# The combining stage of a two-layer transformer kernel: pairs of token tiles, one chain for two roots, V from the copy that q and k use

## The chip, the cores and the metric

The kernel runs on one core of a Trainium2 chip, as one program. The metric is the device time of an execution in microseconds (us), lower is better. An execution consists of the profiled span from the first to the last instruction and about 2 us around it.

## The reference

The kernel computes two transformer layers over 2048 tokens of 512 features in float32. In layer 0 an attention with 16 heads is followed by a mixture of 64 experts; in layer 1 a causal attention with 16 query heads and 4 key heads is followed by a ternary linear layer. Each half ends with a layer norm over the sum with its input. Cut to what the combining stage has to do:

```python
x = _layernorm(x + _L0_ffn_ref(x, ...))          # x2sum holds the sum; this norm is the combining stage's
q = (x @ Wq + bq).reshape(B, T, 16, 32)
k = (x @ Wk + bk).reshape(B, T, 4, 32)
v = (x @ Wv + bv).reshape(B, T, 4, 32)
xq = _apply_rope(q, cos, sin)                     # real * cos - imag * sin, real * sin + imag * cos, in bf16
xk = _apply_rope(k, cos, sin)
...
w_q = clip(round(weight / (mean(abs(weight)) + 1e-5)), -1, 1)   # for the last stage
```

## The kernel before

The program is a row of stages with a barrier between them: attention 0, routing, experts, combining (`combine`), attention 1, and the last stage (`finish`). Only `combine` changes. It reads the sum that the experts left in memory (`x2sum`), 16 tiles of 128 tokens by 512 features. For each tile it does these steps:

- SyncE (SP) loads the tile into one of four buffers `z`.
- VectorE (DVE) takes mean and variance (L1089, L1094, L1098). ScalarE (ACT) makes the square root (L1125). VectorE turns it into 1/root with one Newton step (L1102 to L1114) and scales the tile into `x2` (L1869), which SyncE stores.
- TensorE (PE) turns the tile (L1922) into the bank `ps_t`. ScalarE copies it twice: into `x2T` (L1958), for V, and into `xT_all` (L1959), for q and k.
- TensorE multiplies `x2T` by the V weights into the single bank `ps_v` (L1931), and VectorE adds the bias into `v` (L1877).

For each group of four tiles there are three items: two of q (16 matmul instructions each, since a float32 matmul of 512 columns is issued as two) and one of k (8). TensorE multiplies (L1944) into one of two banks `ps_ab`, ScalarE adds the bias (L1973), GpSimd (POOL) multiplies by the sine (L1831), VectorE by the cosine (L1889) and joins the two (L1894, L1895), and SyncE stores the result (L1807).

Beside that the stage prepares the last stage's weights: it sums their absolute values (L1850), has TensorE spread the sum (L1911), compares (L1858, L1859) and has TensorE make a row of products (L1915).

The order on each engine is written out by `pipeline`: a step for each tile, in which a stage with offset k works on the tile k steps back. The first 8 steps and the last 8 are written out, the 8 between run as a loop of two turns. The offsets are the numbers in these lines:

```python
pipeline(dve, [(2, normed), (4, values), (8, rotate), (0, quantise)], NT, LAG, 4)
pipeline(pe, [(0, quantise), (3, turn), (3, values), (6, products)], NT, LAG, 4)
pipeline(act, [(7, add_bias), (3, turn), (2, lambda n, b: norm.on_scalar(act, n))], NT, LAG, 4)
```

So in a step ScalarE first adds the bias of an item, then copies the turned tile, then makes the root of the next tile; VectorE scales a tile and then adds the bias of an earlier tile's V. TensorE's V matmuls wait until VectorE has read the V before (`v_read`), since there is one bank `ps_v`.

Of the kernel before, what the change touches and what calls it, by code (L numbers as in the profile page):

```python
# [23 lines left out]
P = 128  # L24
# [1042 lines left out]
class Norm:  # L1067


    OPS = 6  # L1070

    def __init__(self, ph, name):
        self.stats = ph.sb(f"{name}_stats", [P, 6])
        self.mv = ph.sb(f"{name}_mv", [P, 2])
        self.eps = ph.sb(f"{name}_eps", [P, 1])
        self.var = ph.sb(f"{name}_var", [P, 1])
        self.root = ph.sb(f"{name}_root", [P, 1])
        self.guess = ph.sb(f"{name}_guess", [P, 1])
        self.fix = ph.sb(f"{name}_fix", [P, 1])
        self.rstd = ph.sb(f"{name}_rstd", [P, 1])  # L1080
        self.seen = ph.sem(f"{name}_seen")
        self.step, self.mv_ready, self.root_ready = ph.sem(f"{name}_step"), ph.sem(f"{name}_mv"), ph.sem(f"{name}_root")

    def prepare(self, dve):
        dve.memset(self.eps[:], LN_EPS).then_inc(self.root_ready, 1)

    def moments(self, dve, z, n):

        dve.bn_stats(self.stats[:], z).then_inc(self.step, 1)  # L1089

    def aggregate(self, dve, n):
        dve.wait_ge(self.step, n * self.OPS + 1)
        dve.sem_inc(self.seen, 1)
        dve.bn_aggr(self.mv[:], self.stats[:]).then_inc(self.mv_ready, 1)  # L1094

    def variance(self, dve, n):
        dve.wait_ge(self.mv_ready, n + 1)
        dve.tensor_scalar(self.var[:], self.mv[:, 1:2], LN_EPS, None, ALU.add).then_inc(self.step, 1)  # L1098

    def guess_it(self, dve, n):  # L1100
        dve.wait_ge(self.root_ready, n + 2)
        dve.reciprocal(self.guess[:], self.root[:]).then_inc(self.step, 1)  # L1102

    def fix_it(self, dve, n):
        dve.wait_ge(self.step, n * self.OPS + 3)
        dve.scalar_tensor_tensor(self.fix[:], self.guess[:], self.var[:], self.guess[:], ALU.mult, ALU.mult).then_inc(self.step, 1)

    def halve(self, dve, n):
        dve.wait_ge(self.step, n * self.OPS + 4)
        dve.tensor_scalar(self.fix[:], self.fix[:], -0.5, 1.5, ALU.mult, ALU.add).then_inc(self.step, 1)  # L1110
# [17 lines left out]
def norms_on_vector(dve, *norms):  # L1128

    for norm, z, n in norms:  # L1130
        norm.moments(dve, z, n)
# [1186 lines left out]
```

## Time and profile before

| | us |
|---|---|
| median of 3 runs | 2845.23 (2842.13 to 2848.63) |
| the profiled execution | 2838.34 |
| its span | 2836.5 |
| TensorE busy in the span | 2476.9 (87%) |
| VectorE, ScalarE, GpSimd busy | 1749.0, 1189.7, 1643.3 |
| granted TensorE clock, mean of the span | 0.946 of full speed |

Busy is the time in which an engine worked on an instruction, waits left out. The granted clock is the mean share of full speed that the chip gave TensorE.

### The profile page before, as it was taken

Reading aid. Unit: us, or ns where it says so; the run is one execution under the profiler, and the core shown is the slowest. Engines: PE = TensorE matmul, PEld = TensorE weight load, DVE = VectorE, ACT = ScalarE, POOL = GpSimd, SP = SyncE. Lnnn points to the kernel's source line nnn. Section 1 sums busy time; section 2 is a strip of 40 time slices with the busy share of each in tenths; the row PEclk is TensorE's granted clock in tenths of the full one; section 3 lists DMA queues with packets and bytes.
Section 4 is the critical chain, followed back from the end, with each engine's and each line's share of the span. In section 5 each row is a group of like instructions: output and inputs, shape, how many; then the busy total and the mean of one; then the engine's idle time right before and its main releaser. Section 6 shows DMA issues by size and latency. Waiting matters only on the chain. (4 is left out here: it accounts for less than half of the span.)

```text
span 2836.5 us, 42643 instructions
## 1 busy us (share of the span) xinstructions
PE 2476.9 (87%) x16082; PEld 1272.7 (45%) x16082; DVE 1749.0 (62%) x2631; ACT 1189.7 (42%) x1557; POOL 1643.3 (58%) x711
## 2 busy tenths in 40 slices
PE   8899999999999999695999999995665788888888
PEld 3344444444444443254777777773332222222234
DVE  5777777666677764088444444443434887787557
ACT  1105555555555555342233333332111355566633
POOL 1007989888999899620456665553014367457743
PEclk9999999999999999898999999997787799999998
DMA  6523345344443434552899999996311000000032
GB/s 220 194 65 75 82 90 123 83 90 108 112 94 79 97 84 88 122 169 77 230 257 243 250 245 241 246 249 156 116 49 37 27 5 9 20 16 5 9 102 88
DMA packets 160680, 330.07 MB, mean 116 GB/s; under 512 B 19728, under 2 KB 72592, under 8 KB 151056
## 3 DMA queue, kind: packets, MB, share of 16 engines
q0 software_dynamic: 39696, 145.77, 24.2%
q1 hardware_dynamic: 120832, 182.17, 19.9%
q8 instruction: 107, 1.75, 0.3%
q14 instruction: 45, 0.37, 0.0%
HBM read 180.30 MB, written 79.17 MB: 91 GB/s over the span
## 5 line engine op out<-in xcount | busy, mean ns | idle before, releaser
L677 DVE TENSOR_REDUCE at_top<-at_pair 128x2 f32<-128x1024 f32 x512 | 622.3, 1220 | 268.9 <-PE at_pair L511 268.8
L369 POOL TENSOR_TENSOR at_acc<-at_acc,at_prob 128x2048 f32<-128x2048 f32 x155 | 721.2, 4653 | 99.9 <-DMA at_prob<-at_prob 74.4
L615 ACT ACTIVATE at_prob<-at_pair 128x1024 f32<-128x1024 f32 x512 | 523.0, 1026 | 487.6 <-PE at_pair L533 469.4
L533 PE MATMUL at_pair<-at_q,at_k 64*128 64x512 f32 x2048 | 415.4, 485 | 0.0
L1005 DVE TENSOR_REDUCE at_top<-at_pair 128x2 f32<-128x1024 f32 (+3 forms) x320 | 329.6, 1059 | 114.2 <-PE at_pair L895 58.2
L981 ACT ACTIVATE at_prob<-at_pair 128x1024 f32<-128x1024 f32 (+3 forms) x320 | 281.2, 896 | 215.3 <-PE at_pair L882 113.4
L511 PE MATMUL at_pair<-at_k,at_q 64*128 64x512 f32 x2048 | 342.6, 416 | 11.8 <-issue 8.2
L1609 PE MATMUL ex_ps_g<-ex_xeT,ex_gu 128*128 128x256 f32 x1536 | 344.4, 381 | 0.0
L1579 POOL DMA_INDIRECT mid_x2sum<-ex_y,ex_to x128 | 206.5, 1613 | 210.5 <-issue 167.1
L1609 PEld LDWEIGHTS ex_ps_g<-ex_xeT,ex_gu 128*128 128x128 f32 x1536 | 288.8, 191 | 37.1
L547 PE MATMUL at_ps_v<-at_prob,v 128*32 128x512 f32 x2048 | 272.8, 605 | 2.4 <-ACT at_both L621 2.4
L511 PEld LDWEIGHTS at_pair<-at_k,at_q 64*128 64x128 f32 x2048 | 174.6, 185 | 132.9 <-ACT at_prob L615 79.3
L813 POOL TENSOR_TENSOR at_acc<-at_acc,at_prob 128x2048 f32<-128x2048 f32 x48 | 217.7, 4534 | 26.6 <-ACT at_prob L981 22.0
L530 PE MATMUL at_pair<-at_shift,at_ones 64*128 64x512 bf16 x1024 | 199.9, 387 | 19.1 <-DVE at_neg L694 11.6
L533 PEld LDWEIGHTS at_pair<-at_q,at_k 64*128 64x128 f32 x2048 | 200.3, 192 | 13.1
L530 PEld LDWEIGHTS at_pair<-at_shift,at_ones 64*128 64x128 bf16 x1024 | 49.1, 93 | 313.4 <-issue 235.5
L1566 POOL DMA_INDIRECT ex_xe<-mid_x,ex_at x128 | 147.9, 1156 | 53.8 <-issue 37.9
L895 PE MATMUL at_pair<-at_k,at_q 64*128 64x512 bf16 (+3 forms) x640 | 119.4, 377 | 59.5 <-DVE at_q L773 21.1
L366 POOL TENSOR_TENSOR at_acc<-at_prob 128x2048 f32<-128x2048 f32 x16 | 73.6, 4601 | 150.3 <-ACT at_prob L615 150.3
L931 PE MATMUL at_ps_v<-at_prob,v 128*32 128x512 f32 (+3 forms) x1280 | 156.8, 563 | 4.3 <-ACT at_raw L988 4.3
L1676 DVE TENSOR_TENSOR ex_hid<-ex_silu,ex_ps_g 128x256 f32<-128x256 f32 x64 | 26.9, 421 | 200.3 <-ACT ex_silu L1634 200.3
L917 PE MATMUL at_pair<-at_q,at_k 64*128 64x512 bf16 (+3 forms) x640 | 116.8, 366 | 30.7 <-DVE at_top L1005 22.9
(239 smaller groups left out, 3246.3 us busy)
## 6 DMA issues: line engine op xcount, KB each, us to landing
at_prob<-at_prob POOLq DMA_DIRECT2D x65, 1024.0 KB, 7.4
ex_gu<-in_gate_up SPq DMA_DIRECT2D x64, 768.0 KB, 6.2
mid_qk<-at_k SPq DMA_DIRECT2D x64, 256.0 KB
ex_dn<-in_down SPq DMA_DIRECT2D x64, 256.0 KB, 4.3
at_k<-mid_qk SPq DMA_DIRECT2D x8, 1024.0 KB, 9.3
at_q<-mid_qk SPq DMA_DIRECT2D x32, 256.0 KB, 6.4
at_q<-mid_qk SPq DMA_DIRECT2D x128, 64.0 KB, 5.5
mid_ctx<-at_ctx SPq DMA_DIRECT2D x32, 256.0 KB, 2.3
```

The source lines that it names most:

```text
L369: pool.tensor_tensor(acc[u % 2][:], acc[u % 2][:], prob[s % NP][:], ALU.add).then_inc(pool_done, 1)
L511: mm = pe.matmul(bank("top", n)[:, r, :], q[u % 3][p][o][at, j * P:(j + 1) * P], k[g % 2][p][at, part * QC:(part + 1) * QC], start=(o == 0 ...
L530: pe.matmul(to[:, r, :], ones2[at, :], shift[u % 2][p][at, :], start=True, stop=False)
L533: mm = pe.matmul(to[:, r, :], k[g % 2][p][at, kt * P:(kt + 1) * P], q[u % 3][p][o][at, :], start=False, stop=(o == 1))
L547: mm = pe.matmul(ps_v[h * D:(h + 1) * D, :], v_sb[:, kt, d:d + D], prob[s % NP][:, h, :], start=(s == first), stop=(s == last), skip_group ...
L615: act.activation(prob[s % NP][:, 2 * p:2 * p + 2, :], bank("score", 2 * s + p)[:], ACT.Exp, scale=D ** -0.5).then_inc(exp_done, 1)
L677: dve.reduce_max(top[u % 2][:, 2 * p:2 * p + 2, j, part], bank("top", n)[:], AX).then_inc(top_done, 1)
L813: pool.tensor_tensor(acc[u % 2][:], acc[u % 2][:], prob[s % NP][:], ALU.add).then_inc(pool_done, 1)
L981: act.activation(prob[s % NP][:, 2 * p:2 * p + 2, lo:], bank("score", 2 * s + p)[:, :, lo:], ACT.Exp).then_inc(exp_done, 1)
L1005: dve.reduce_max(top[u % 2][:, 2 * p:2 * p + 2, j, part], bank("top", n)[:, :, 0:plan.keys(n)], AX).then_inc(top_done, 1)
L1579: pool.indirect_dma_start(t["x2sum"], bass.IndirectOffsetOnAxis(ap=to[b][:, c:c + 1], axis=0), y[b][:, c, :], None, compute_op=ALU.add).th ...
L1609: mm = pe.matmul(ps_g[b][:, n, :], gu[b][:, k, lo:hi], xeT[b][:, k, :], start=(k == 0), stop=(k == HC - 1))
```

## The change

`combine` is written anew in rounds. A round r takes a pair of tiles, 2r and 2r+1, and there are 8 rounds of pairs and up to 4 steps more for what trails. Nothing is looped any more. The class `Norm` is gone; what stands in its place is code like the routing stage's.

- The two tiles of a pair share one chain of small operations: variances, roots and factors are 128x2 arrays. VectorE takes the moments and makes a factor and an offset; the scaling itself (`x2 = z * rstd + offset`) is done by ScalarE.
- The turned tile is copied once, into `xT_all`, and V reads it from there (`x2T` is gone). There are two banks `ps_t`, and `ps_v` holds a pair.
- The items stand beside the pairs by `items(r)`: from round 2 on an even round has the two q items of a group, an odd round its k item. TensorE makes the first item ahead of V and the second behind it.
- There are 8 buffers `z`, 4 of `x2` and 2 for the sine product, which therefore no longer waits for the rotation before it. Four z are loaded ahead of the weights, and the rope table `cs` after eight z. The rotation of an item stands on VectorE a round after its product.

The diff, cut to its core:

```diff
--- before.py
+++ after.py
...
+    NR = NT // 2
+    QUANT_OPS = 10
 
     ITEM = [((0, 2 * P), P, (0, 2)), ((P, 3 * P), P, (1, 3)), ((0,), KR, None)]
+
+    def items(r):
+
+        g, odd = r // 2 - 1, r % 2
+        if not 0 <= g < NQ:
+            return []
+        return [g * ITEMS + 2] if odd else [g * ITEMS, g * ITEMS + 1]
...
-        z = [ph.sb(f"z{b}", [P, H]) for b in range(4)]
-        x2 = [ph.sb(f"x2{b}", [P, H]) for b in range(2)]
-        x2T = ph.sb("x2T", [P, HC, P])
+        z = [ph.sb(f"z{b}", [P, H]) for b in range(8)]
...
-        by_sin = ph.sb("by_sin", [P, 2, QC])
+        by_sin = [ph.sb(f"by_sin{b}", [P, 2, QC]) for b in range(2)]
...
-        norm = Norm(ph, "norm")
-        ps_t = ph.ps("ps_t", [P, HC, P])
-        ps_v = ph.ps("ps_v", [P, VD])
...
+                def load(n):
+                    if n >= 8:
+                        sp.wait_ge(x2_ready, n - 7)
+                    sp.dma_start(z[n % 8][:], token_tile(t["x2sum"], n)).then_inc(z_in[n % 8], 16)
+
+                def store(n):
+                    sp.wait_ge(x2_ready, n + 1)
+                    sp.dma_start(token_tile(t["x2"], n), x2[n % 4][:]).then_inc(x2_out[n % 4], 16)
...
+                for r in range(NR + 4):
+                    if r < NR:
+                        store(2 * r)
+                        store(2 * r + 1)
+                    for n in range(8 + 2 * r, min(10 + 2 * r, NT)):
+                        load(n)
...
-                def normed(n, b):
-                    dve.wait_ge(z_in[b], (n // 4 if isinstance(n, int) else (n - b) // 4) * 16 + 16)
-                    dve.wait_ge(x2_out[b % 2], visits(n, b % 2) * 16 + 16)
-                    norm.on_vector(dve, z[b][:], n)
-                    dve.tensor_scalar(x2[b % 2][:], z[b][:], norm.mv[:, 0:1], norm.rstd[:], ALU.subtract, ALU.mult).then_inc(x2_ready, 1)
-                    dve.wait_ge(x2_ready, n + 1)
-                    dve.sem_inc(z_used, 1)
...
-                pipeline(dve, [(2, normed), (4, values), (8, rotate), (0, quantise)], NT, LAG, 4)
...
+                def values(r):
+                    if r >= 1:
+                        pe.wait_ge(v_read, r)
+                    for b in range(2):
+                        n = 2 * r + b
+                        pe.wait_ge(t_read, n + 1)
+                        for c in range(HC):
+                            mm = pe.matmul(ps_v[:, b, :], xT_all[:, c, n * P:(n + 1) * P], wv[:, c, :], start=(c == 0), stop=(c == HC - 1))
+                    mm.then_inc(v_full, 1)
...
+                for r in range(NR + 2):
...
+                    if r < NR:
+                        turn(2 * r)
+                        turn(2 * r + 1)
+                    if r == 0:
                         pe.wait_ge(w_in, 32)
-                    pe.wait_ge(t_read, 2 * n + 4)
-                    pe.wait_ge(v_read, n + 1)
-                    for c in range(HC):
-                        mm = pe.matmul(ps_v[:], x2T[:, c, :], wv[:, c, :], start=(c == 0), stop=(c == HC - 1))
-                    mm.then_inc(v_full, 1)
-
...
-                pipeline(pe, [(0, quantise), (3, turn), (3, values), (6, products)], NT, LAG, 4)
+                    for i in items(r)[0:1]:
+                        product(i)
+                    if r < NR:
+                        values(r)
+                    for i in items(r)[1:2]:
+                        product(i)
...
+                def normed(r):
+                    act.wait_ge(var_ready, r + 1)
+                    act.activation(root[:], var[:], ACT.Sqrt).then_inc(root_ready, 1)
+                    act.wait_ge(rstd_ready, r + 1)
+                    for b in range(2):
...
+                        act.activation(x2[n % 4][:], z[n % 8][:], ACT.Identity, scale=rstd[r % 2][:, b:b + 1],
+                                       bias=offset[r % 2][:, b:b + 1]).then_inc(x2_ready, 1)
...
+                def turn(n):
                     act.wait_ge(t_full, n + 1)
-                    act.wait_ge(v_full, n + 1)
-                    act.activation(x2T[:], ps_t[:], ACT.Copy).then_inc(t_read, 1)
-                    act.activation(xT_all[:, :, ds(n * P, P)], ps_t[:], ACT.Copy).then_inc(t_read, 1)
...
-                pipeline(act, [(7, add_bias), (3, turn), (2, lambda n, b: norm.on_scalar(act, n))], NT, LAG, 4)
...
+                normed(0)
+                for r in range(NR + 2):
+                    if r < NR:
+                        turn(2 * r)
+                        turn(2 * r + 1)
+                    if r + 1 < NR:
+                        normed(r + 1)
+                    if r == 2:
+                        act.wait_ge(rope_in, 64)
+                    for i in items(r):
+                        add_bias(i)
+
...
+                def moments(r):
+                    for b in range(2):
+                        n = 2 * r + b
+                        dve.wait_ge(z_in[n % 8], 16 * (n // 8 + 1))
+                        v = c.mark(dve.bn_stats(stats[b][:], z[n % 8][:]))
+                    dve.wait_ge(step, v)
+                    for b in range(2):
+                        v = c.mark(dve.bn_aggr(mv[:, b, :], stats[b][:]))
+                    dve.wait_ge(step, v)
+                    dve.tensor_scalar(var[:], mv[:, :, 1], LN_EPS, None, ALU.add).then_inc(var_ready, 1)
+
+                def scales(r):
+                    dve.wait_ge(root_ready, r + 1)
+                    done(dve.reciprocal(guess[:], root[:]))
+                    done(dve.scalar_tensor_tensor(fix[:], guess[:], -0.5, guess[:], ALU.mult, ALU.mult))
+                    done(dve.tensor_tensor(fix[:], fix[:], var[:], ALU.mult))
+                    done(dve.scalar_tensor_tensor(rstd[r % 2][:], fix[:], 1.5, guess[:], ALU.add, ALU.mult))
+                    dve.scalar_tensor_tensor(offset[r % 2][:], mv[:, :, 0], -1.0, rstd[r % 2][:], ALU.mult, ALU.mult).then_inc(rstd_ready, 1)
+                    dve.wait_ge(rstd_ready, r + 1)
+
+                def values(r):
+                    dve.wait_ge(v_full, r + 1)
+                    dve.tensor_tensor(v_sb[:, 2 * r:2 * r + 2, :], ps_v[:], bv[:].unsqueeze(1).to_broadcast([P, 2, VD]), ALU.add).then_inc(v_read, 1)
...
+                moments(0)
+                scales(0)
+                for r in range(NR + 3):
+                    if r + 1 < NR:
+                        moments(r + 1)
+                    if 1 <= r <= NR:
+                        if r == 1:
+                            dve.wait_ge(w_in, 32)
+                        values(r - 1)
+                    if r + 1 < NR:
+                        scales(r + 1)
+                    if r == 3:
+                        dve.wait_ge(cs_in, 16)
+                    for i in items(r - 1):
+                        rotate(i)
+                    quantise(r)
```

How the order of instructions moves is shown at three places. The first is TensorE from the fourth turned tile to the second q item before, and rounds 2 to 4 after. In the names `cb_ps_t` is the bank of the turned tile, `cb_ps_v` that of V and `cb_ps_ab` that of an item. Before:

```order
L1922 MATMUL cb_ps_t<-cb_ident,cb_x 128x128 x4
L1931 MATMUL cb_ps_v<-cb_wv,cb_x2T 128x128 x4
L1944 MATMUL cb_ps_ab<-cb_xT_all,cb_wq 128x512 x8
L1915 MATMUL cb_ps_r<-last_wt,cb_beta_row 128x512 x4
L1922 MATMUL cb_ps_t<-cb_ident,cb_x 128x128 x4
L1931 MATMUL cb_ps_v<-cb_wv,cb_x2T 128x128 x4
L1944 MATMUL cb_ps_ab<-cb_xT_all,cb_wq 128x512 x8
```

After:

```order
L1770 MATMUL cb_ps_t<-cb_ident,cb_x 128x128 x8
L1791 MATMUL cb_ps_ab<-cb_xT_all,cb_wq 128x512 x8
L1780 MATMUL cb_ps_v<-cb_wv,cb_xT_all 128x128 x8
L1791 MATMUL cb_ps_ab<-cb_xT_all,cb_wq 128x512 x8
L1770 MATMUL cb_ps_t<-cb_ident,cb_x 128x128 x8
L1791 MATMUL cb_ps_ab<-cb_xT_all,cb_wk 128x512 x4
L1780 MATMUL cb_ps_v<-cb_wv,cb_xT_all 128x128 x8
L1770 MATMUL cb_ps_t<-cb_ident,cb_x 128x128 x8
L1791 MATMUL cb_ps_ab<-cb_xT_all,cb_wq 128x512 x8
L1780 MATMUL cb_ps_v<-cb_wv,cb_xT_all 128x128 x8
```

Before, each tile's turn is followed at once by its V and then by an item. Now a pair is turned, an item comes next, V of the pair follows, and in even rounds a second item.

The second place is ScalarE at the first item of q before, and rounds 2 and 3 after. `cb_norm_root` and `cb_root` are the square roots, `cb_ab` the item with its bias, `cb_x` the scaled tile. Before:

```order
L1125 ACTIVATE cb_norm_root<-cb_norm_mv,cb_norm_eps 128x1
L1973 ACTIVATE cb_ab<-cb_ps_ab,cb_bq 128x512 x2
L1958 ACTIVATE cb_x2T<-cb_ps_t 128x512
L1959 ACTIVATE cb_xT_all<-cb_ps_t 128x4x128
L1125 ACTIVATE cb_norm_root<-cb_norm_mv,cb_norm_eps 128x1
```

After:

```order
L1836 ACTIVATE cb_xT_all<-cb_ps_t 128x4x128 x2
L1824 ACTIVATE cb_root<-cb_var 128x2
L1831 ACTIVATE cb_x<-cb_z,cb_offset,cb_rstd 128x512 x2
L1850 ACTIVATE cb_ab<-cb_ps_ab,cb_bq 128x512 x4
L1836 ACTIVATE cb_xT_all<-cb_ps_t 128x4x128 x2
L1824 ACTIVATE cb_root<-cb_var 128x2
L1831 ACTIVATE cb_x<-cb_z,cb_offset,cb_rstd 128x512 x2
L1850 ACTIVATE cb_ab<-cb_ps_ab,cb_bk 64x512 x2
```

The root stood behind the bias and two copies of one tile. Now the bias adds stand behind the root and the scaling of the next pair, and one copy for each tile is left.

The third place is VectorE, before from one tile's moments to the bias add on an earlier tile's V, and after from the rotation of the second q item in round 3 to the start of the next pair's root chain. `cb_rot` is the rotated item, `cb_mass` the sum of absolute weights, `v` the V with its bias. Before:

```order
L1089 BN_STATS cb_norm_stats<-cb_z 128x6
L1094 BN_AGGR cb_norm_mv<-cb_norm_stats 128x2
L1098 TENSOR_SCALAR cb_norm_var<-cb_norm_mv 128x1
L1102 RECIPROCAL cb_norm_guess<-cb_norm_root 128x1
L1106 SCALAR_TENSOR_TENSOR cb_norm_fix<-cb_norm_guess,cb_norm_var 128x1
L1110 TENSOR_SCALAR cb_norm_fix<-cb_norm_fix 128x1
L1114 TENSOR_TENSOR cb_norm_rstd<-cb_norm_guess,cb_norm_fix 128x1
L1869 TENSOR_SCALAR cb_x<-cb_z,cb_norm_mv,cb_norm_rstd 128x512
L1877 TENSOR_TENSOR v<-cb_ps_v,cb_bv 128x128
```

After:

```order
L1902 TENSOR_TENSOR cb_by_cos<-cb_ab,cb_cs 128x1024
L1907 TENSOR_TENSOR cb_rot<-cb_by_cos,cb_by_sin 128x512
L1908 TENSOR_TENSOR cb_rot<-cb_by_cos,cb_by_sin 128x512
L1915 TENSOR_REDUCE cb_mass<-cb_wf 128x1
L1917 COPY cb_beta_row<-cb_beta 128x128 x4
L1875 BN_STATS cb_stats<-cb_z 128x6 x2
L1878 BN_AGGR cb_mv<-cb_stats 128x2 x2
L1880 TENSOR_SCALAR cb_var<-cb_mv 128x2
L1893 TENSOR_TENSOR v<-cb_ps_v,cb_bv 128x256
L1884 RECIPROCAL cb_guess<-cb_root 128x2
```

The bias add on V stood behind the scaling of a tile. Now it stands behind the moments of a pair and ahead of that pair's root chain, with the rotations and the quantising of the round before ahead of it.

## Rows read from the trace of the kernel before

**Rows 1.** Stretches of the span: length, busy us of each engine, granted clock, DMA share, GB/s.

```profile
1500.00:1550.00 50.00, 46.58 (x213) 36.43 (x212) 24.14 (x54) 15.82 (x30) 31.14 (x23) 1.00 0.96 238
...
1969.90:2002.00 32.10, 12.20 (x50) 10.45 (x51) 16.67 (x54) 6.68 (x14) 0.64 (x3) 0.50 0.90 315
2149.00:2167.50 18.50, 18.47 (x40) 7.75 (x38) 4.78 (x7) 2.53 (x4) 5.31 (x2) 0.92 0.07 21
1969.90:2179.20 209.30, 128.04 (x362) 73.62 (x362) 78.93 (x192) 37.65 (x74) 32.71 (x16) 0.76 0.25 85
```

**Rows 2.** Waits in the combining stage: who for whom, us in total, times, longest.

```profile
DVE cb_norm_guess L1102 <- ACT cb_norm_root L1125: 88.0, 16, 12.4
...
PE cb_ps_v L1931 <- DVE v L1877: 58.5, 14, 5.3
```

**Rows 3.** Timeline of one tile's loop: start, us, engine, line [idle before <-releaser].

```profile
2027.57 1.27 ACT L1973 ACTIVATE cb_ab<-cb_ps_ab,cb_bq 128x512 f32<-128x512 f32 x2 [11.73 <-PE cb_ps_ab L1944]
...
2030.05 0.30 ACT L1125 ACTIVATE cb_norm_root<-cb_norm_mv,cb_norm_eps 128x1 f32<-128x1 f32 x1
...
2031.21 0.55 DVE L1869 TENSOR_SCALAR cb_x<-cb_z,cb_norm_mv,cb_norm_rstd 128x512 f32<-128x512 f32 x1
2032.03 0.29 DVE L1877 TENSOR_TENSOR v<-cb_ps_v,cb_bv 128x128 f32 x1 [0.27 <-DVE cb_x L1869]
...
2032.47 2.05 PE L1931 MATMUL cb_ps_v<-cb_wv,cb_x2T 128*128 128x128 f32 x8 [4.50 <-DVE v L1877]
```

**Rows 4.** Timeline: TensorE's work at the low and the high level.

```profile
2002.11 8.55 PE L1944 MATMUL cb_ps_ab<-cb_xT_all,cb_wq 128*128 128x512 f32 x16
...
2010.50 3.60 PE L1915 MATMUL cb_ps_r<-last_wt,cb_beta_row 128*128 128x512 f32 x8
...
2013.93 0.60 PE L1922 MATMUL cb_ps_t<-cb_ident,cb_x 128*128 128x128 f32 x4
...
2017.84 1.15 PE L1931 MATMUL cb_ps_v<-cb_wv,cb_x2T 128*128 128x128 f32 x8 [3.31 <-DVE v L1877]
```

**Rows 5.** Groups by line and shape in the stage: busy us, mean ns | idle before.

```profile
L1889 DVE TENSOR_TENSOR cb_by_cos<-cb_ab,cb_cs 128x1024 f32<-128x1024 f32 x8 | 9.8, 1219 | 10.7 <-ACT cb_ab L1973 10.5
L1958 ACT ACTIVATE cb_x2T<-cb_ps_t 128x512 f32<-128x512 f32 x16 | 9.6, 597 | 35.4 <-PE cb_ps_t L1922 33.9 <-ACT cb_ab L1973 1.5
...
L1894 DVE TENSOR_TENSOR cb_rot<-cb_by_cos,cb_by_sin 128x512 bf16<-128x512 f32 x8 | 5.5, 692 | 5.9 <-POOL cb_by_sin L1831 4.7 <-DVE cb_by_cos L1889 1.2
...
L1859 DVE SCALAR_TENSOR_TENSOR last_wt<-cb_wf,cb_bar,cb_signs 128x2048 fp32r<-128x2048 f32 x1 | 2.4, 2351 | 0.0
...
L1850 DVE TENSOR_REDUCE cb_mass<-cb_wf 128x1 f32<-128x2048 f32 x1 | 2.3, 2276 | 0.0
...
L1858 DVE TENSOR_SCALAR cb_signs<-cb_wf,cb_bar 128x2048 f32<-128x2048 f32 x1 | 1.3, 1286 | 0.0
```

**Rows 6.** Timeline of a pair's chain in the routing stage.

```profile
1244.76 1.27 DVE L1415 BATCH_NORM_STATS2 rt_stats<-rt_z 128x6 f32<-128x512 f32 x2
...
1246.55 0.20 ACT L1361 ACTIVATE rt_root<-rt_var 128x2 f32<-128x2 f32 x1 [4.16 <-DVE rt_var L1420]
...
1247.57 0.16 DVE L1428 SCALAR_TENSOR_TENSOR rt_offset<-rt_mv,rt_rstd 128x2 f32<-128x2 f32 x1
...
1247.77 1.52 ACT L1368 ACTIVATE rt_x<-rt_z,rt_offset,rt_rstd 128x512 f32<-128x512 f32 x2 [1.02 <-DVE rt_offset L1428]
```

**Rows 7.** Timeline at the stage's start: the first tile's moments.

```profile
1974.27 0.69 DVE L1089 BATCH_NORM_STATS2 cb_norm_stats<-cb_z 128x6 f32<-128x512 f32 x1 [4.22 <-DMA cb_z<-mid_x2sum]
```

**Rows 8.** DMA issues of the stage: KB each, median us to landing.

```profile
cb_cs<-in_rope SPq DMA_DIRECT2D x1, 2048.0 KB, 11.0
```

**Rows 9.** Timeline at the stage's end: the last item's bias.

```profile
2167.51 1.39 ACT L1973 ACTIVATE cb_ab<-cb_ps_ab,cb_bk 64x512 f32<-64x512 f32 x2 [2.17 <-PE cb_ps_ab L1944]
```

**Rows 10.** Timeline: a sine product on GpSimd and a small operation of VectorE.

```profile
2063.04 2.34 POOL L1831 TENSOR_TENSOR cb_by_sin<-cb_ab,cb_cs 128x1024 f32<-128x1024 f32 x1 [14.26 <-ACT cb_ab L1973]
...
2064.41 0.99 DVE L1106 SCALAR_TENSOR_TENSOR cb_norm_fix<-cb_norm_guess,cb_norm_var 128x1 f32<-128x1 f32 x1
```

More of the change, by code:

```diff
@@ new lines, in load, with store_item @@
+                def load(n):
[5 more added lines that the diff above has]
+                    sp.dma_start(token_tile(t["x2"], n), x2[n % 4][:]).then_inc(x2_out[n % 4], 16)
+                def store_item(i):
+                    g, u = divmod(i, ITEMS)
+                    sp.wait_ge(rot_ready, 2 * i + 2)
+                    for half in range(2):
+                        cols = slice(g * QC, (g + 1) * QC)
+                        dst = t["q1"][u * 8:(u + 1) * 8, half, :, cols] if u < 2 else t["k1"][:, half, :, cols]
+                        sp.dma_start(dst, rot[u][0:ITEM[u][1], half, :]).then_inc(stored[u], 16)
@@ new lines, in values, with product @@
+                def values(r):
[4 more added lines that the diff above has]
+                        pe.wait_ge(t_read, n + 1)
+                        for c in range(HC):
+                            mm = pe.matmul(ps_v[:, b, :], xT_all[:, c, n * P:(n + 1) * P], wv[:, c, :], start=(c == 0), stop=(c == HC - 1))
+                    mm.then_inc(v_full, 1)
+                def product(i):
+                    g, u = divmod(i, ITEMS)
+                    w = wk if u == 2 else wq
+                    pe.wait_ge(t_read, 4 * g + 4)
+                    if i >= 2:
+                        pe.wait_ge(ab_full, 2 * i - 2)
+                    for half, o in enumerate(ITEM[u][0]):
+                        for c in range(HC):
+                            mm = pe.matmul(ps_ab[i % 2][:, half, :], w[:, c, o:o + P], xT_all[:, c, g * QC:(g + 1) * QC],
+                                           start=(c == 0), stop=(c == HC - 1))
+                    mm.then_inc(pair_full, 1)
@@ L1934, in products @@
-                def products(n, u):
-                    if u == ITEMS:
-                        return
-                    w = wk if u == 2 else wq
-                    if u == 0:
-                        pe.wait_ge(rope_in, 64)
-                        pe.wait_ge(t_read, 2 * n + 10)
-                    pe.wait_ge(pair_free, pair_used(n, u))
-                    for half, o in enumerate(ITEM[u][0]):
-                        for c in range(HC):
-                            mm = pe.matmul(ps_ab[u % 2][:, half, :], w[:, c, o:o + P], xT_all[:, c, ds((n - u) * P, QC)],
-                                           start=(c == 0), stop=(c == HC - 1))
-                    mm.then_inc(pair_full, 1)
@@ L1974, in add_bias @@
[L1974 to L1978 removed]
+                            src, add = ps_ab[i % 2][at, 0, :], bk[at, :]
+                        act.activation(ab[i % 2][0:rows, half, :], src, ACT.Identity, bias=add).then_inc(ab_full, 1)
+                normed(0)
[5 more added lines that the diff above has]
+                        normed(r + 1)
+                    if r == 2:
+                        act.wait_ge(rope_in, 64)
+                    for i in items(r):
+                        add_bias(i)
```

293 lines of the change are left out of this document (102 added, 191 removed).

## Prediction

> **What bounds the kernel now.** The change touches only the combining stage, so I first found its ends in the timeline and then cut the span there. The stretches [rows 1] give the stage 209.3 us, from its first instruction at 1969.9 to the first of the next stage at 2179.2. TensorE is busy for 128.0 us of it, at a mean granted clock of 0.76, and every other engine for less than 79. No engine is full, so a chain of waits sets the length.
>
> The waits [rows 2] say which chain. TensorE sits idle 58.5 us in 14 waits ahead of the V matmuls (4.2 us each), all released by VectorE's bias add on V. VectorE itself sits 88.0 us in 16 waits for the square root that ScalarE makes, one per tile. The timeline of one tile [rows 3] joins the two. The q/k product ends, ScalarE adds the product's bias (2027.57, 1.27 us), then copies the turned tile twice, and only then, at 2030.05, makes the root. Now VectorE can scale the tile (2031.21) and after that, because it stands behind in its order, add the bias to the previous V (2032.03). That frees the bank for which the V matmuls at 2032.47 waited. This loop is run for each of 16 tiles.
>
> The idle time is paid a second time. After it the V matmuls of a tile take 2.05 us [rows 3]; in a place where the clock was still high they take 1.15 [rows 4]. An item of q (16 instructions) that begins at the low level takes 8.55 us, while eight at the high level follow one another in 3.43 us (2010.50 to the next group at 2013.93), so 6.86 for 16 [rows 4]. 1.2 and 2.4 GHz are the levels.
>
> **The change, part by part.** The base is the profiled execution, 2838.34 us (span 2836.5); the median shown is 2845.23, 6.9 higher. I sum the stage against 209.3 us and take the gain from the median.
>
> *Removed from the loop.* V now comes from the same copy as q and k, so V of a pair waits for its own tiles' copies and for the reading of the pair's V before it, and no longer for the root. The second copy goes: 16 times 0.6 us of ScalarE [rows 5]. One root chain serves two tiles; the routing stage has that very chain, 3.0 us from the first moments (1244.76) to the end of the offset (1247.73), of which 1.2 lie behind the start of the root (1246.55) [rows 6]. Scaling moves from VectorE (0.55 us a tile, [rows 3]) to ScalarE, where a pair takes 1.52 us in the routing stage [rows 6]. ScalarE's sum is 16 x 0.76 - 16 x 0.6 - 8 x 0.3 = about 0, on an engine busy for 37.7 of 209.3 us [rows 1].
>
> *The new chain beside the products.* In an odd round TensorE turns a pair (1.2 us), makes one k item (3.4) and V of the pair (2.3): 6.9 us. Beside it ScalarE ends a bias add (1.3), copies the pair (1.2) and makes the root (0.2); VectorE's five small operations follow (1.0); ScalarE scales the pair (1.5). The pair is ready some 5.2 us after the round's start, so it is hidden, with 1.7 us to spare. In an even round TensorE has 17.2 us of work and the chain is hidden many times over.
>
> *Head.* The first V and turn work has no products to hide behind. From the stage's start: the first z lands at 4.4 us (1974.27, [rows 7]), the pair's chain takes 3.2 (3.0 and the second z's lag), two scalings 1.5, two turns 1.6 behind the first scaling, so near 10.6 V of the first pair begins (4.1 at the low level), with the second chain (root, scales, scaling: 2.7) beside it; turns and V of the second pair take 6.2, and the turns of the third, which wait for its chain as long, end the head some 2 us later (4.4 + 3.2 + 1.5 + 1.6 + 4.1 + 6.2 + 2 = 23.0, less half a us of overlap). The first product starts near 22.5 us; before, it starts at 32.2 (2002.11, [rows 4]). The third pair's scaling needs the first x2 store landed. That store is issued near 8.5 us, behind the 2 MB rope table, which takes 11.0 us to land [rows 8] and is issued near 7; store and table both land by 19 us, when the scaling wants them. What hides the wait is that margin; without it the head grows by up to 3 us.
>
> *TensorE from the first product on, high level.* Eight items of q at 6.86 and four of k at 3.43: 68.6. V of twelve tiles at 1.15: 13.8. Turns of ten tiles at 0.6: 6.0. The two weight products: 0.3 + 3.4. Sum 92.1 us.
>
> *The added wait.* VectorE now rotates two items, quantises, takes moments, and only then adds the bias of V, and TensorE's next V waits for that. Two rotations cost 2 x (1.22 + 2 x 0.69) = 5.2, up to 2.3 more when GpSimd's sine product falls between; quantising costs 2.3 + 0.6 in round 3 and, with the two-operand pass of 2.35 and the compare of 1.3, 4.3 in round 5 [rows 5]; moments 1.9. Counted from the odd round's start (4.5 us to the scales) the bias add on V (0.4) ends at 14.9 to 17.2 ahead of round 4 and, with the longer quantising, at 16.3 to 18.6 ahead of round 6. TensorE wants the bank at 6.9 + 1.2 + 6.9 = 15.0. I take the middles, 1.1 us of idle in round 4 and 2.4 in round 6: 3.5 in all, bounds 0 and 8. Behind the waiting V matmuls stands a q item, and nothing else waits for it.
>
> *The clock.* An item that opens low costs 8.55 - 6.86 = 1.7. I count it at the first product and once after a wait: 3.4; bounds 1.7 and 8.
>
> *Tail.* From the last product's end (2167.5, where the last bias add begins) to the next stage: 11.7 us before [rows 9]. The last chain (bias, sine, rotation, store) is the same: 11.7, bounds 10.7 and 12.5.
>
> *Nothing.* More z buffers, unrolled code and the moved loads are set to zero. The transfers are covered by a stage in which the DMA engines are busy a quarter of the time [rows 1]; if a z pair came late, its round would grow by the lateness, and at worst by the 4.2 us that the first z takes with nothing ahead of it [rows 7].
>
> Sum: 22.5 + 92.1 + 3.5 + 3.4 + 11.7 = 133.2 us against 209.3: 76.1 less. On the profiled execution 2762.2, on the median 2769.1. With every bound on the good side (head 20.5) the stage is 125.0 and the time 2761; on the bad side (head 25) 145.6 and 2781.
>
> **Rivals.** *Rounds that open low.* Each of six rounds pays again what a wait costs now: the item 1.7, V of a pair 1.8, two turns 0.9, together 4.4; six rounds 26, of which 3.4 are counted: 2792. For it: nearly every tile in the trace opens low after a 4 us wait [rows 3]. Against it: the new waits are shorter and only two, and the experts' stage, whose waits for TensorE are short, holds a granted clock of 1.00 at 46.6 us busy of 50 [rows 1]. By the Trainium skill (TensorE: Matmul & The Clock Gate, section HAM oscillation), bursts of matmuls parted by waits fall back to the slow clock and each burst pays again; that speaks for this rival, and the trace shows it in the stage before. Chance 0.12.
>
> *VectorE and GpSimd lock each other.* A 128x1 operation that takes 0.22 us took 0.99 when GpSimd's 2.34 us sine product ran, and both ended at the same time, 2065.40 [rows 10]. In the change the sine product starts as soon as the bias is added, so it can fall on the small root chain. If half of the 12 fall on the path, 6 x 2.34 = 14 more: 2783; all, 28: 2797. Against it: in odd rounds 1.7 us are spare, in even ones ten. The Trainium skill (SBUF — State Buffer, section SBUF: two separate sides) states that the shared port pair is an exclusive lock held for a whole instruction; by that rule it would be this rival, and the row agrees. Chance 0.10.
>
> *The chain stays on the path.* If the order above is misread and each pair still waits as each tile does now, eight waits of 4.2 and their slow openings stay: 34 + 10 less gain, about 2813. Chance 0.05.
>
> *Slower.* TensorE never gets the high level: 92.1 of work becomes 184.2, waits vanish beside it, and the stage is 22.5 + 184.2 + 11.7 = 218.4, so 2854. It turns the sign once over 0.90 of that work runs low. For it: the first 32 us of the stage run at 0.50 [rows 1]. Against it: the one stretch of this stage with TensorE full, 2149 to 2167.5, is at 0.92 [rows 1]. Chance 0.03.
>
> **Numbers.** Forecast 0.69 (its own range 2761 to 2781), then 0.12, 0.10, 0.05 and 0.03 as above, 0.01 for no change. A measurement of this kernel tells about 0.2% (5.7 us) from none. Faster: 0.69 + 0.12 + 0.10 + 0.05, less a little for what I overlook: 0.95; same 0.02, slower 0.03. The range goes from 2753 (below the good bound by the runs' own scatter) to 2796, which takes in the first two rivals.
>
> **What would show it.** Right: the stage lasts 125 to 146 us; TensorE has no long wait from the first product to the last but two of some us ahead of V in rounds 4 and 6; the granted clock in that stretch is over 0.9; a V pair takes 2.3 us. Wrong: V or turn matmuls wait in every round (chain on the path), small VectorE operations of over 1 us in odd rounds (lock), products at 0.86 us an instruction throughout (clock), or scaling that waits for stores in the head.

## The result, and the profile after

The changed kernel takes 2769.59 us (median of 4 runs, 2765.82 to 2770.72), beside 2845.5 for the kernel before on the same chip: a ratio of 0.9739, 95% interval [0.9721, 0.9756], so 74 us less by the ratio (76 by the two medians). Forecast were 2769 and a range of 2753 to 2796. The profiled execution is 2765.82 us long, its span 2764.0, at a mean granted clock of 0.952.

First the stretches of the changed kernel, columns as in [rows 1]: the stage up to the first product, from there to the last product's end, the tail, and the whole stage.

```profile
1970.95:1994.09 23.14, 10.50 (x57) 9.81 (x58) 9.98 (x37) 9.21 (x15) 0.64 (x3) 0.65 0.96 345
1994.09:2094.79 100.70, 94.18 (x307) 51.07 (x306) 56.50 (x93) 27.86 (x48) 29.30 (x11) 0.93 0.26 93
2094.79:2106.00 11.21, 0.00 (x0) 0.00 (x0) 5.94 (x5) 1.37 (x2) 4.11 (x3) 0.72 0.12 35
1970.95:2106.00 135.05, 104.69 (x362) 60.88 (x362) 72.42 (x135) 38.44 (x65) 34.05 (x16) 0.87 0.37 131
```

The stage went from 209.3 us to 135.05, the clock in it from 0.76 to 0.87. TensorE has its 362 matmuls as before, but is busy for 104.7 us in place of 128.0, because more of them run at the high level of the clock.

Next the waits in the stage, columns as in [rows 2]. (A wait that ends at the stage's start also counts what lies ahead of it: 23.7 of the 28.0 us for the turns.)

```profile
PE cb_ps_t L1770 <- ACT cb_x L1831: 28.0, 2, 23.7
...
DVE cb_guess L1884 <- ACT cb_root L1824: 23.7, 5, 8.8
```

VectorE waits 23.7 us in 5 places for a root, where it waited 88.0 in 16. The groups of the stage by line, columns as in [rows 5], have TensorE's wait ahead of V, 8.0 us against 58.5, and what the new parts cost: a scaling of 0.8 us on ScalarE, one copy back of 0.6, a bias add on V of 0.42 for two tiles.

```profile
L1780 PE MATMUL cb_ps_v<-cb_wv,cb_xT_all 128*128 128x128 f32 x128 | 20.9, 332 | 8.0 <-DVE v L1893 8.0
...
L1831 ACT ACTIVATE cb_x<-cb_z,cb_offset,cb_rstd 128x512 f32<-128x512 f32 x16 | 12.2, 806 | 14.8 <-DVE cb_offset L1888 9.1 <-DMA mid_x<-cb_x 5.7
...
L1836 ACT ACTIVATE cb_xT_all<-cb_ps_t 128x512 f32<-128x512 f32 x16 | 8.9, 597 | 5.3 <-PE cb_ps_t L1770 5.3
...
L1893 DVE TENSOR_TENSOR v<-cb_ps_v,cb_bv 128x256 f32<-128x256 f32 x8 | 3.4, 420 | 10.0 <-PE cb_ps_v L1780 10.0
```

In place of the loop of one tile [rows 3] there is now this: a timeline of an odd round (2011 to 2018) and of the round after it, with some lines of the other engines.

```profile
2011.24 1.04 PE L1770 MATMUL cb_ps_t<-cb_ident,cb_x 128*128 128x128 f32 x8
...
2012.12 3.60 PE L1791 MATMUL cb_ps_ab<-cb_xT_all,cb_wk 128*128 128x512 f32 x8
...
2012.79 2.35 POOL L1760 TENSOR_TENSOR cb_by_sin<-cb_ab,cb_cs 128x1024 f32<-128x1024 f32 x1 [6.18 <-ACT cb_ab L1850]
...
2014.01 1.14 DVE L1885 SCALAR_TENSOR_TENSOR cb_fix<-cb_guess 128x2 f32<-128x2 f32 x1
...
2015.55 1.95 PE L1780 MATMUL cb_ps_v<-cb_wv,cb_xT_all 128*128 128x128 f32 x16
...
2017.34 1.04 PE L1770 MATMUL cb_ps_t<-cb_ident,cb_x 128*128 128x128 f32 x8
...
2018.21 7.03 PE L1791 MATMUL cb_ps_ab<-cb_xT_all,cb_wq 128*128 128x512 f32 x16
...
2018.43 1.23 DVE L1902 TENSOR_TENSOR cb_by_cos<-cb_ab,cb_cs 128x1024 f32<-128x1024 f32 x1
...
2018.66 3.20 POOL L1760 TENSOR_TENSOR cb_by_sin<-cb_ab,cb_cs 64x1024 f32<-64x1024 f32 x1 [3.52 <-ACT cb_ab L1850]
2019.69 2.72 DVE L1907 TENSOR_TENSOR cb_rot<-cb_by_cos,cb_by_sin 128x512 bf16<-128x512 f32 x1
...
2022.94 2.27 DVE L1915 TENSOR_REDUCE cb_mass<-cb_wf 128x1 f32<-128x2048 f32 x1
...
2025.67 1.28 DVE L1875 BATCH_NORM_STATS2 cb_stats<-cb_z 128x6 f32<-128x512 f32 x2
...
2027.34 0.42 DVE L1893 TENSOR_TENSOR v<-cb_ps_v,cb_bv 128x256 f32<-128x256 f32 x1
...
2027.81 3.56 PE L1780 MATMUL cb_ps_v<-cb_wv,cb_xT_all 128*128 128x128 f32 x16 [2.57 <-DVE v L1893]
...
2056.32 3.78 PE L1780 MATMUL cb_ps_v<-cb_wv,cb_xT_all 128*128 128x128 f32 x16 [3.94 <-DVE v L1893]
```

In the odd round turns, items and V follow one another without idle; VectorE's small operation of 1.14 us, held until GpSimd's sine product ends at 2015.14 as in [rows 10], costs TensorE nothing. The only two long waits of the stretch stand where they were forecast, ahead of V in rounds 4 and 6: VectorE is busy with rotating, quantising and moments before it adds the bias that frees V's bank (2027.34). After them V of a pair takes 3.56 and 3.78 us against 1.95.

In the head (the stage up to the first product) the moments of the third pair wait for their z tiles, and the first scaling that reuses a buffer waits for its store:

```profile
1979.26 0.45 SPq L1725 DMA_DIRECT2D cb_cs<-in_rope  x1
...
1979.76 0.96 SPq L1705 DMA_DIRECT2D mid_x<-cb_x  x2
...
1983.73 1.29 DVE L1875 BATCH_NORM_STATS2 cb_stats<-cb_z 128x6 f32<-128x512 f32 x2 [2.24 <-DMA cb_z<-mid_x2sum]
...
1986.02 2.05 PE L1780 MATMUL cb_ps_v<-cb_wv,cb_xT_all 128*128 128x128 f32 x16 [1.49 <-DVE v L1893]
...
1986.65 0.16 DVE L1888 SCALAR_TENSOR_TENSOR cb_offset<-cb_mv,cb_rstd 128x2 f32<-128x2 f32 x1
...
1991.46 1.52 ACT L1831 ACTIVATE cb_x<-cb_z,cb_offset,cb_rstd 128x512 f32<-128x512 f32 x2 [5.72 <-DMA mid_x<-cb_x]
```

### The profile page after: what moved, and what is told of

The parts are those of the page before. It is cut to its first block and busy times, and to the rows that moved or that the text cites. A ratio compares the mean times of both kernels' runs of the same rounds, so it can differ in the third digit from the quotient of the medians.

```text
span 2764.0 us, 42240 instructions
## 1 busy us (share of the span) xinstructions
PE 2458.4 (89%) x16082; PEld 1264.2 (46%) x16082; DVE 1742.6 (63%) x2574; ACT 1190.4 (43%) x1549; POOL 1642.8 (59%) x711
## 5 line engine op out<-in xcount | busy, mean ns | idle before, releaser
L917 PE MATMUL at_pair<-at_q,at_k 64*128 64x512 bf16 (+3 forms) x640 | 116.6, 365 | 30.7 <-DVE at_top L1005 22.9
```

## The experiments

The theories are two. **Wait theory**: the 74 us come from breaking the loop from product to V, idle time and the low clock that follows it. **Work theory**: they come from fewer copies, chains and scalings. A third question is what the changed kernel still loses. Stage lengths below are of the profiled executions; "the rest" is the span from the stage's end on, 657.3 us before and 658.0 after.

**a0_after**, the changed kernel again, as the base of its set. 

> The changed kernel itself, beside the kernel before on the same chip, as the measure for the others. Both theories expect the 0.974 of before seen already, near 2769 us, with a stage of about 135 us.

2765.79 us, ratio 0.9723 [0.9708, 0.9738]; stage 135.2, with waits of 5.60 (store), 2.57 and 3.93.

**e5_vfirst**: the kernel before, two stages of VectorE's order exchanged.

```diff
-pipeline(dve, [(2, normed), (4, values), (8, rotate), (0, quantise)], NT, LAG, 4)
+pipeline(dve, [(4, values), (2, normed), (8, rotate), (0, quantise)], NT, LAG, 4)
```

> The kernel before with one edit: VectorE takes the bias add of the previous V ahead of the scaling of the next tile, so that V no longer waits for the root; everything else (two copies back, one chain per tile, V after the copy) is as before. Wait theory (the gain came from breaking the loop product, bias, copies, root, scaling, bias of V, V): in a tile of the trace of before V starts at 2032.47, and by its own copy alone it could start near 2029.6 (bias 1.27 and one copy 0.60 behind the product's end at 2027.57), some 2.8 us earlier in 8 to 12 tiles: 20 to 30 us faster than before. Work theory (the gain came from fewer copies, chains and scalings): no operation is removed, 0 to 5 us.

2802.1 us, ratio 0.9845 [0.9829, 0.9861]: 44 us less, without an operation removed; the stage is 169.8. The work theory's 0 to 5 falls, but the wait theory's 20 to 30 were too small as well. A tile in the timeline of TensorE, e5:

```profile
2022.22 0.60 PE L1922 MATMUL cb_ps_t<-cb_ident,cb_x 128*128 128x128 f32 x4
2025.06 1.16 PE L1931 MATMUL cb_ps_v<-cb_wv,cb_x2T 128*128 128x128 f32 x8 [2.24 <-ACT cb_xT_all L1959]
2026.06 3.60 PE L1944 MATMUL cb_ps_ab<-cb_xT_all,cb_wk 128*128 x8
```

The wait fell from 4.5 us [rows 3] to 2.24, and behind it V takes 1.16 in place of 2.05. That I had left out of the expectation: after the shorter wait the clock is mostly still high. Behind nine such waits of 2.18 to 2.30 us V takes 1.16 eight times; an item that follows such a V at once takes its high 7.03 or 3.60 three times in five, where in the kernel before none does. By the Trainium skill (TensorE: Matmul & The Clock Gate, section HAM oscillation) bursts that waits part fall back to the slow clock and pay each time; here V paid behind the waits of 4.5 us, and behind most of those of 2.24 it did not.

**e6_vfirst_rootfirst**: in addition, ScalarE's copies and root ahead of its bias add.

```diff
-pipeline(act, [(7, add_bias), (3, turn), (2, lambda n, b: norm.on_scalar(act, n))], NT, LAG, 4)
+pipeline(act, [(3, turn), (2, lambda n, b: norm.on_scalar(act, n)), (7, add_bias)], NT, LAG, 4)
```

> The kernel before with two edits of order: the bias add of V ahead of the scaling on VectorE as above, and on ScalarE the copies of the turned tile and the root ahead of the bias add on the previous product. No operation is removed. Wait theory: V then waits for the turn and one copy only, so nearly all of the 58.5 us of waits ahead of V goes, some 3.5 us in 14 tiles, and part of the clock comes back: 35 to 50 us faster than before. Work theory: 0 to 5 us.

2801.3 us, ratio 0.9842 [0.9824, 0.986]; the stage is 163.1, 46 us less than before, as the wait theory has it. V still waits 14.1 us in 12 places for the copy, 1.2 each, and 7.7 in 3 for the bias add. So 46 of the stage's 74 us can be had by order alone. As for the other 28: in e6 the first product starts 28.9 us in, and from there to the last product's end TensorE is idle for 21.2 of 122.5 us, against 23.1 and 6.5 in the changed kernel; how much of that each part of the rewriting removes was not run apart, but for what e10 shows. (In the profiled executions the rest is 663.3 us in e6 and 656.5 in e5, so the time is no better than e5's; see e11.)

**e10_vearly_adjacent**: what the items beside the pairs are worth. With V's bias add early (e1, further down), V stands directly behind its pair's turns.

```diff
-                    for i in items(r)[0:1]:
-                        product(i)
                     if r < NR:
                         values(r)
-                    for i in items(r)[1:2]:
+                    for i in items(r):
                         product(i)
```

> The changed kernel with the early bias add of V, and V of a pair directly behind the pair's turns on TensorE, with all items after it, so that no item lies between the turn and V. Cover theory (the item between them hides the copy and the bias add of the V before): V waits in each of six rounds with products for the copy, some 1.2 us, and after an odd round for the bias add too: 7 to 14 us longer than the 123.2 us of the early bias add alone, with no V starting low as long as the waits stay under 2.5 us. Rival (V's place does not matter, TensorE has the same work): 0 to 2 us longer.

2756.75 us, ratio 0.971 [0.9687, 0.9734]. The stage is 131.1 us against 123.2 in e1: 7.9 more, at the low end of the cover theory. V waits 6.3 us for the copy, 0.6 of them in the head:

```profile
PE cb_ps_v L1780 <- ACT cb_xT_all L1834: 6.3, 6, 1.7
```

**e4_copyback**: the changed kernel with a copy of its own for V again, 16 copies more on ScalarE.

```diff
+                    act.activation(x2T[n % 2][:], ps_t[n % 2][:], ACT.Copy).then_inc(t_read, 1)
                     act.activation(xT_all[:, :, n * P:(n + 1) * P], ps_t[n % 2][:], ACT.Copy).then_inc(t_read, 1)
```

> The second copy of each turned tile is put back, and V reads from it: 16 times 0.6 us on ScalarE, everything else as changed. Wait theory (the gain comes from the broken loop, and ScalarE's work lies beside the products): 3 to 5 us more than the changed kernel, in the head and where the odd rounds' chain has less than 1.2 us to spare. Work theory (the gain comes from operations saved on a busy ScalarE): the full 9.6 us or more.

2770.67 us, 4.9 above a0 (0.9748 [0.9733, 0.9763], touching a0's interval); the stage, 134.2, is not longer, though ScalarE is busy for 46.0 us of it against 38.4. So not the 9.6 of the work theory: in the stage the copy is hidden now. Whether the time is really 4.9 us longer, these runs do not settle.

**e8_vearly_chains**: e1 with a root and five small operations for each tile again.

```diff
-                    act.activation(root[:], var[:], ACT.Sqrt).then_inc(root_ready, 1)
+                    act.activation(root[:, 0:1], var[:, 0:1], ACT.Sqrt)
+                    act.activation(root[:, 1:2], var[:, 1:2], ACT.Sqrt).then_inc(root_ready, 1)
...
+                    for b in range(2):
+                        o = slice(b, b + 1)
+                        done(dve.reciprocal(guess[:, o], root[:, o]))
```

> The changed kernel with the early bias add of V, and each tile with a root and five small operations of its own again (two chains one behind the other in each pair, then both scalings). Hidden theory: the 1.2 us that a second chain costs (0.2 on ScalarE, 5 times 0.2 on VectorE) lies beside the products in all rounds with products and shows in the head alone: the stage is 1 to 4 us longer than the 123.2 us with the early bias add alone. Work theory (each chain counts): 8 times 1.2, so 9.6 us longer.

The stage is 123.2 us, as in e1, but from first to last product it is 89.5 against 88.1, made up by a shorter head. In two odd rounds the turns now begin a little late (2015.03 and 2038.33, 2.06 and 2.09 us behind V's start, elsewhere 1.78), so the 1.2 us of a second chain just use up what the hiding left. The median, 2756.3 (0.9707 [0.9684, 0.973]), is higher than e1's on another chip, by more than the stages differ; which the trace does not explain. So: 1.4 of the work theory's 9.6 us show in the stretch of products, the others are hidden; the time is unsettled.

**e1_vearly**: the bias add of V between the rotations and the quantising in odd rounds, in place of behind the next moments.

```diff
                     for i in items(r - 1):
                         rotate(i)
+                    if r % 2 and r < NR:
+                        values(r)
                     quantise(r)
```

> VectorE adds the bias on V of an odd round right behind that round's rotations, ahead of quantising and of the next moments. Wait theory (TensorE's idle in rounds 4 and 6 is the V bank, and the low clock behind it is its consequence): the waits of 2.6 and 3.9 us go, V of those two rounds falls from 3.6 and 3.8 to 2.0 us and the item behind from 7.2 and 8.2 to 7.0, so 9 to 11 us less than the changed kernel, near 2759. Rival (the end of the stage is set by VectorE's and GpSimd's work on the items, and TensorE's waits lie beside it): 0 to 3 us less.

2749.81 us, ratio 0.9671 [0.9656, 0.9685], 16.0 below a0; the stage is 123.2, 12.0 less. Both waits are gone, and V of round 4 takes 1.95 again:

```profile
2018.52 7.03 PE L1791 MATMUL cb_ps_ab<-cb_xT_all,cb_wq 128*128 128x512 f32 x16
2025.39 1.95 PE L1780 MATMUL cb_ps_v<-cb_wv,cb_xT_all 128*128 128x128 f32 x16
2027.17 7.03 PE L1791 MATMUL cb_ps_ab<-cb_xT_all,cb_wq 128*128 128x512 f32 x16
```

The two waits were 6.5 us. The matmuls behind them took 4.6 us more in a0 than here (V 3.68 and 3.79 against 1.95, an item 8.10 against 7.03), so the two waits and their low openings cost 11.1 together. The remaining 0.9 of the 12.0 is not the edit's: the first product took 8.46 in a0 and 7.61 here.

**e3_cslate** moves the load of the 2 MB rope table behind the first two stores; **e2_x2buf** gives eight buffers `x2` in place of four, so that no scaling in the head waits for a store.

```diff
-                sp.dma_start(cs[:], t["rope1"]).then_inc(cs_in, 16)
                 for r in range(NR + 4):
...
+                    if r == 0:
+                        sp.dma_start(cs[:], t["rope1"]).then_inc(cs_in, 16)
```

```diff
-        x2 = [ph.sb(f"x2{b}", [P, H]) for b in range(4)]
+        x2 = [ph.sb(f"x2{b}", [P, H]) for b in range(8)]
```

> The 2 MB rope table is loaded behind the first two stores instead of ahead of them. Table theory (ScalarE's 5.7 us wait for a landed store in the head comes from the table ahead of that store): the wait nearly goes, the first product starts 4 us earlier and TensorE does not open low there, so 4 to 7 us less than the changed kernel. Rival (the store lands late for another reason, its own write or the loads of z and q weights): 0 to 1 us less, the wait stays over 4 us.

> The changed kernel with eight buffers for the scaled tiles in place of four, so that no scaling in the head waits for a landed store; the rope table is issued where it was. If the wait of 5.6 us for the store is what the head loses: 3 to 5 us less than the changed kernel, with the first product opening 2 to 3 us earlier and at 7.0 us, as with the late rope table. If it was the late rope table itself that helped there (other transfers landing sooner): 0 to 1 us.

e3: 2762.04 us (0.9719 [0.9702, 0.9735]), stage 130.7; e2: 2763.24 (0.9707 [0.9688, 0.9726]), stage 128.7. By the times neither can be told from the changed kernel; by the traces both lose the wait for the store, and the first product starts 21.6 and 19.8 us in, against 23.6, and takes 7.03 in place of 8.46. So in the head the wait was the cost, and not the table as such. The stage is 4.5 and 6.5 us shorter, where 4 to 7 and 3 to 5 were expected. In e3 the first product starts 2.0 us earlier and not 4, because z landed late instead (VectorE waits 4.29 us for it, V of the second pair 4.27).

**e7_all** puts e1, e2 and e3 together; **e11_all_again** is the same kernel once more.

> The changed kernel with three edits together: the bias add of V ahead of quantising in odd rounds, the rope table behind the first stores, eight buffers for scaled tiles. If the waits add up as they did apart (16.0 and 3.8 us on the medians, 12.0 and 4.5 in the profiles): 2744 to 2748, 16 to 20 less than the changed kernel. If both shorten the same stretch: 2750, no better than the early bias add alone.

> The three edits together once more. Its first profile had a stage of 116.6 us, 6.6 shorter than with the early bias add alone, and yet the same median: the rest of the span behind the stage was 662.1 us against 654.7. Clock theory (in the next stage the instructions begin at the same times up to 45 us in, and then the place at which the clock rises decides, which differs from one execution to the next): the stage is again 116 to 117 us, the rest is 654 to 658 where the clock first rises later than 13 us into the next stage and about 662 where it rises before, and the median lies between 2745 and 2750. Rival (a shorter stage itself delays the next one, by what it leaves in the queues): the rest is 662 again, whatever the clock does.

e7: 2749.76 us (0.966 [0.9644, 0.9676]); e11: 2744.05 (0.9673 [0.965, 0.9697]). The stage is 116.6 and 117.7, some 6 us shorter than e1's, and yet the ratios are e1's, so the three edits together are shown to beat e1 in the stage alone. The rest is 662.1 in e7 and 657.0 in e11, so it is not the shorter stage that makes it long, and the rival named ahead of e11 falls. The next stage begins with the same instructions at the same times, up to 45.06 us in. There TensorE's timeline has, first in e1, then in e7:

```profile
2139.91 0.29 PE L917 MATMUL at_pair<-at_q,at_k 64*128 64x256 bf16 x2
```

```profile
2134.36 0.40 PE L917 MATMUL at_pair<-at_q,at_k 64*128 64x256 bf16 x2
```

In e1 the clock has risen by this instruction, in e7 it has not. The stretches from 40 to 110 us into that stage, e1, e7, e11:

```profile
2134.85:2204.85 70.00, 55.89 (x552) 16.66 (x548) 62.04 (x58) 33.59 (x41) 24.43 (x7) 0.94 0.06 16
```

```profile
2129.30:2199.30 70.00, 56.59 (x517) 16.64 (x517) 57.95 (x54) 30.90 (x38) 19.89 (x6) 0.85 0.06 16
```

```profile
2124.77:2194.77 70.00, 56.76 (x545) 16.89 (x541) 60.18 (x57) 32.57 (x40) 22.60 (x7) 0.90 0.05 16
```

The three executions at 0.85 here (e2, e6, e7) have a rest of 662.1 to 663.3; the eleven others, at 0.90 to 0.97, one of 653.5 to 658.0. The rise at 45 us alone does not part them: in e11 the same instruction takes 0.40 too. What the three have alone is a clock that first rises between 12 and 13 us into the stage (0.60 to 0.73 in that us, 0.50 in the others), as the clock theory of e11 has it, and that is low once more between 60 and 64. That stretch in e7 and in e11:

```profile
2149.30:2153.30 4.00, 3.56 (x26) 0.90 (x28) 2.85 (x4) 0.97 (x3) 0.00 (x0) 0.57 0.00 0
```

```profile
2144.77:2148.77 4.00, 3.37 (x38) 0.93 (x36) 3.96 (x5) 2.10 (x4) 0.00 (x0) 1.00 0.00 0
```

So with the course of the clock, which differs between executions of one kernel, goes a difference of 4 to 10 us, more than some of these edits bring. What sets that course was not tested. The Trainium skill (TensorE: Matmul & The Clock Gate, section What's actually happening) calls the clock's observation free-running, not restarted with a kernel; e7 and e11, one code with two courses of the clock, agree.

**e9_head**: e7, with the z tiles of the third and fourth pair loaded ahead of the weights of q and k, and the first V's bias add ahead of the third pair's moments.

```diff
+                for n in range(4, 8):
+                    load(n)
                 sp.dma_start(wq[:], t["wq1"].rearrange("(c p) o -> p c o", p=P)).then_inc(rope_in, 16)
...
+                    if r == 1:
+                        dve.wait_ge(w_in, 32)
+                        values(0)
                     if r + 1 < NR:
                         moments(r + 1)
```

> The three edits together, and in the head the second group of z tiles loaded ahead of the weights of q and k, and the bias add of the first V ahead of the moments of the third pair. If the late z of the third pair is what the head still waits for (VectorE waits 2.1 us for it, V of the second pair 1.2 us): the stage is 1 to 3 us shorter than 116.6. If the weights of q and k then land late: the first product waits, and the stage is 0 to 4 us longer.

2741.32 us, ratio 0.965 [0.963, 0.967], the best of all, though not to be told from e11. The stage is 116.4, within a us or so of e7 and e11, so the 1 to 3 us are not shown, though V of the second pair no longer waits for a bias add. What is left is TensorE without a gap, from first to last product:

```profile
1988.60:2076.14 87.54, 87.53 (x308) 46.92 (x306) 56.35 (x94) 27.93 (x49) 29.35 (x11) 1.00 0.37 133
```

## Why the prediction was right, and where its terms were not

The mechanism held, and the stage, forecast at 133.2 us, took 135.05. But the terms missed by more than the sum, and cancelled, which is luck; so is it that the median came within 1 us, as the stage alone was off by 1.9 and the four runs spread over 5:

| | forecast | measured | from |
|---|---|---|---|
| head | 22.5 | 23.1 | stretch |
| TensorE's work, high level | 92.1 | 87.5 | e9, the same work without a wait |
| added waits | 3.5 | 6.5 | 2.57 + 3.94 |
| low-level openings | 3.4 | 6.7 | 100.7 - 87.5 - 6.5 |
| tail | 11.7 | 11.2 | stretch |

- **Removed from the loop**: right. V waits for the root nowhere, and the loop's order alone is worth 46 us of stage (e6); the second copy and the single chains are hidden in the new order (e4, e8 in the stage), so in that order their removal saves little; what it would have saved in the order of before was not run. The copies of 0.6 us and the scaling of 0.8 came as priced.
- **The new chain beside the products**: right in that it is hidden. The 1.7 us to spare were too many: the small operation that GpSimd's sine product held took 1.0 of them, and e8's 1.2 us more begin to show.
- **Head**: right by accident. The first z landed sooner (moments at 2.8 us from the start against 4.4 in the kernel before), and V of the second pair ran at the high level (2.05 for the pair, forecast 4.1), so the third pair's scales were ready 15.9 us in. But the table was issued 8.3 us in and not near 7, and the store, which I let land by 19 us, when the scaling would want it, released its buffer at 20.5. ScalarE stood idle for 5.72 us, 4.6 of them with the scales ready. The step that failed is "What hides the wait is that margin". e2 and e3 take the wait out. (In a0 V of the second pair ran low, 3.55, and the head was 23.6 all the same.)
- **TensorE's work**: mis-sized. I added durations of instructions that stood alone, 1.15 for V and 0.6 for a turn; one behind the other, V of a pair takes 1.78 from its start to the next instruction's, not 2.3, and the turns of a pair 0.87, not 1.2. Six and five of them make 4.8 us.
- **The added wait**: the right places, but I took the middle of its bounds. The sine product of the item of k fell between the rotations both times (2.72 us in place of 0.69 for one), so the high ends of my own count, 17.2 - 15.0 and 18.6 - 15.0, were the nearer: 2.2 and 3.6 against 2.57 and 3.94. That product ran 3.20 us where 2.34 was the row; it began while VectorE's cosine product still ran (2018.43, 1.23 us).
- **The clock**: one item at the first product (8.67) and one behind a wait were counted; both waits were followed by low-level matmuls, and V of the pair, which the sum left out, paid most: 1.6 and 1.8 us.
- **Tail**: as forecast, within 0.5.
- **Nothing**: the moved loads were not free. I argued with DMA engines busy a quarter of the time, which is the mean of the stage; in its head the share was 0.90 before [rows 1] and 0.96 after. The z tiles of the third pair landed late there, VectorE waited 2.24 us for them, and V of the second pair 1.49 for the bias add behind. In the changed kernel the wait for the store hides that lateness, since it ends later.

The rivals: rounds that open low did so twice, not six times. The lock appeared in odd rounds and was hidden there; ahead of the two waits it made one rotation 2.0 us longer, which is most of the first wait of 2.57 and half of the second of 3.94. The chain did not stay on the path. The slower one had no sign: the products' stretch has 0.93. Two of the signs I had named for being wrong did appear, a small VectorE operation of over 1 us in odd rounds (1.14) and a scaling that waits for a store; the first was hidden, the second is in the head's 23.1.

## What to carry to other kernels

An engine that is idle in a loop may be waiting for the order of another engine's queue, not for its work: follow the releaser back, and try an exchange of two stages before rebuilding anything; here it gave 44 of the 74 us. When a wait ahead of TensorE is priced, the matmuls behind it belong to the price; in e1 11.1 us came back for 6.5 of waiting. A mean over a stage can hide a resource that is nearly full at its start, as the DMA share did here. And when edits of some us are compared, compare the stage in the trace as well, because the rest of the span can scatter by more.

## What the runs showed that I had not expected

- The rest of the span, the same instructions in every kernel, took 653.5 to 663.3 us, with the course of the clock early in the next stage going along.
- V behind a wait of 2.24 us mostly took 1.16 (e5), behind 4.5 us 2.05 [rows 3]; in the changed kernel a wait of 2.57 was followed by the low level already, while in the kernel before V once took 1.15 behind 3.31 [rows 4]. So the length of the wait alone does not tell what follows.
- A store of 256 KB issued 0.5 us behind a 2 MB load was free 11.7 us after its issue (1979.76 to 1991.46); its median in the stage is 3.7 us from issue to landing.

```profile
mid_x<-cb_x SPq DMA_DIRECT2D x16, 256.0 KB, 3.7
cb_cs<-in_rope SPq DMA_DIRECT2D x1, 2048.0 KB, 11.4
```
